# A recommender tower in steps of 256 samples, with two samples in each gram product

## The chip, the cores and the metric

The kernel runs on one core of a Trainium2 chip. The metric is the device time of one execution in microseconds (us). The core's engines work side by side and meet only at semaphores: PE (TensorE, matrix products; the profile shows its weight loads apart, as PEld), DVE (VectorE), ACT (ScalarE), POOL (GpSimd, which here issues the gathers) and SP (SyncE, which issues the plain transfers). Each engine runs its own list of instructions in order.

## What is computed

For each of 2048 samples, 26 table rows of 128 numbers are looked up by their ids; the dot products of all pairs among them and with the dense vector go through three layers.

```python
e = jnp.stack([tbl_0[ids[:, 0]], tbl_1[ids[:, 1]], ..., tbl_25[ids[:, 25]]], axis=1)
sd = jnp.einsum('bfd,bd->bf', e, dense)
ss = jnp.einsum('bfd,bgd->bfg', e, e)
pairs = ss[:, iu, ju]                      # upper triangle, without the diagonal
z = jnp.concatenate([dense, sd, pairs], axis=1)
h = jnp.concatenate([z, dense], axis=1)
h = jnp.maximum(h @ W_top1 + b_top1, 0.0)  # 607 to 512
h = jnp.maximum(h @ W_top2 + b_top2, 0.0)  # 512 to 256
y = h @ W_top3
```

## The kernel before

The samples are 16 tiles of 128. Four tiles make a quad (512 samples), two a duo.

**Two ways to look up.** Eight tables of 1000 rows are held on the chip, as 125 partitions of eight rows, each split into a high and a low part (`split_table`, `set_high`). For them the ids of one table are spread over all partitions by a product with `pick` (`spread_ids`, L433), DVE compares them with the row numbers (`set_pack`, L260: a pack is two of the eight chunks for 512 samples), and PE multiplies the one-hot pack with the table's parts (`lookup`, L447), four products of 512 columns per pack, four packs per table; ACT copies the sum into `vecT` (`drain_sum`, L317). The other 18 tables are gathered from memory: POOL issues one indirect transfer of 128 rows per table and tile (L228), two tables and two tiles to a group, into a ring of six groups. PE transposes a group (`transpose_rows`, L463), ACT copies it into `vecT` (`drain_rows`, L323). POOL may refill a group when the transposes that read it have signalled `vec_filled`.

**Gram.** `vecT` holds, per sample, 27 vectors as columns. `gram` (L473) makes one product per sample, 26 columns held and 26 moving, four samples side by side in four groups of 32 output partitions; half a tile fills a bank. ACT copies it out (`drain_gram`, L332, one copy), DVE transposes blocks and packs the triangle with 26 copies (`turn`, L271, L277). PE transposes the packed pairs (L487), ACT copies them (L340).

**Layers.** Layer 1 (L495 the dense part, L499 the pairs), layer 2 (L509), the last layer (L517), in units that ACT drains with ReLU (L349).

**Order.** The lists of PE and ACT are written out by hand: dictionaries such as `ROWS_AFTER` and `LAYER1_AFTER` say after which of the 32 packs of a quad a unit stands. In the gram stage of a quad its half tiles alternate with the first eight packs of the next quad, and the last three row groups and two transposes of pairs stand between the tiles (`ROWS_AFTER_GRAM`, `PAIRS_AFTER_GRAM`). The layers of a quad stand among the lookups of the next; those of the last quad among and behind its own gram (`last`).

Of the kernel before, what the change touches and what calls it, by code (L numbers as in the profile page):

```python
# [7 lines left out]
BATCH, FEATS, DIM = 2048, 26, 128  # L8
# [4 lines left out]
KT = 3  # L13
KP = PAIRS // KT
TILES = 16
P = 128


def build(nc, dense_t, ids, ids_t, tables, weights, y):
    fp32, fp32r, fp16, i32 = (mybir.dt.float32, mybir.dt.float32r, mybir.dt.float16, mybir.dt.int32)  # L20
    ALU, ACT = mybir.AluOpType, mybir.ActivationFunctionType

    TD, TQ = 2, 4
    DUOS, QUADS = TILES // TD, TILES // TQ
    DS, QS = TD * P, TQ * P
# [6 lines left out]
    assert all(tables[f].shape[0] == RP * c for f, c in zip(ONEHOT, CH)) and NG % 2 == 0  # L32
# [10 lines left out]
    GROUPS = NG // FG  # L43
    ROWS_RING = 6
# [3 lines left out]
    HALF = 16  # L48
    BL = 32
    PAD = BL - GC  # L50
# [6 lines left out]
    ROWS_IN_A = 15  # L57
    ROWS_AFTER, ROWS_AT_FIRST = {}, {}
    for j in range(ROWS_IN_A):
        ROWS_AFTER.setdefault(max(AHEAD, 31 - 23 * (ROWS_IN_A - 1 - j) // 12), []).append(j)  # L60
        ROWS_AT_FIRST.setdefault(max(j, 31 - 5 * (ROWS_IN_A - 1 - j) // 2), []).append(j)
    ROWS_AFTER_GRAM = {0: [15], 1: [16, 17]}
    TURN_AFTER = {3: [0], 5: [1], RING - 1: [2], RING + 1: [3]}
    PAIRS_AFTER_GRAM = {2: 0, 3: 1}
    LAYER1_AFTER = {8: (0, 0), 9: (0, 1), 11: (0, 2), 13: (0, 3), 20: (1, 0), 22: (1, 1), 24: (1, 2), 26: (1, 3)}
    LAYER2_AFTER = {14: (0, 0), 16: (0, 1), 28: (1, 0), 29: (1, 1)}
    LAYER3_AFTER = {17: 0, 31: 1}
    PAIRS_AFTER = {18: 2, 19: 3}

    LAST_HALF = 20  # L70

    VEC_USES = 2 * GROUPS + 2 * TQ

    def rows_at(q, j):
        return VEC_USES * q + {15: 17, 16: 20, 17: 21}.get(j, j)

    def gram_at(q, t, h):
        return VEC_USES * q + {0: 15, 1: 18, 2: 22, 3: 24}[t] + h

# [3 lines left out]
    def pairs_of(c, n):  # L83
        end = PAD + PAIRS - c * (c + 1) // 2
        return slice(end - 1, end - 1 - n if end > n else None, -1)
# [4 lines left out]
    with ctx:  # L90
# [10 lines left out]
        rows = sb("rows", [P, ROWS_RING, FG, TD, DIM])  # L101
        xT = sb("xT", [P, 2, QS])
        vecT = sb("vecT", [P, QS, VECS])
        parts = sb("parts", [RP, PARTS, sum(CH), DIM], fp32r)
        onehot = sb("onehot", [RP, RING, PW, QS], fp32r)
        lines = sb("lines", [65, BATCH], fp16)
        idsT = lines[0:NH, :]
        y_half = [lines[32 * (h + 1):32 * (h + 1) + 1, :].bitcast(fp32) for h in range(2)]
        ids_i = vecT[0:NH, :, :].rearrange("n s v -> n (s v)")[:, 0:BATCH].bitcast(i32)
        pick = sb("pick", [NH, NH, P], fp16)  # L110
        row_f = sb("row_f", [RP, CH_MAX])
        row_i = sb("row_i", [RP, CH_MAX], i32)
        ident = sb("ident", [P, P])

        late_len = max(2 * (PAD + PAIRS) + KT * DS + 3 * BL * GC + (M1 + M2) * DS, (RAWS + HIGHS) * CH_MAX * DIM)
# [10 lines left out]
        pairs = late_view(2 * (PAD + PAIRS)).rearrange("p (t m) -> p t m", t=2)  # L126
# [27 lines left out]
        gathered = [sem(f"gathered{n}") for n in range(ROWS_RING)]  # L154
        ones_set, ident_set, pick_set = sem("ones_set"), sem("ident_set"), sem("pick_set")
# [16 lines left out]
        def _(sp):  # L172
# [12 lines left out]
            def load_x(q):  # L185
                if q >= 2:
                    sp.wait_ge(work_filled, NW * (2 * (q - 2) + 1) + W2)
                sp.dma_start(xT[:, q % 2, :], dense_t[:, q * QS:(q + 1) * QS]).then_inc(x_loaded[q % 2], 16)
# [438 lines left out]
```

## Time and profile before

| | us |
|---|---|
| median of three runs | 578.99 (578.88 to 580.9) |
| the profiled execution | 579.65 |
| its span, first to last instruction | 577.8 |
| PE busy | 379.4 |
| POOL busy | 277.1 |
| DVE busy | 227.0 |
| ACT busy | 178.4 |

The rows come from one profiled execution. The page lists busy time and the waits of each engine and the chain of work that ended last. "remote" or "another core or an unknown queue" as the end of a wait means that the profile sees no instruction that ended just then and could have ended it; "issue" means that the engine waited for nothing that the profile shows. A view of stretches gives the busy time of each engine in cuts of the span, with the number of its instructions in brackets. The ends of matmuls are modelled; their starts are recorded. The granted share of PE's clock stands in the view of stretches: 0.50 is 1.2 GHz and 1.00 is 2.4 GHz.

### The profile page before, as it was taken

How to read it: one execution, taken by the hardware profiler on the slowest of the kernel's cores; microseconds unless marked ns; L12 is line 12 of the kernel's file. 1: busy time of each engine (PE TensorE's matmuls, PEld its weight loads, DVE VectorE, ACT ScalarE, POOL GpSimd, SP SyncE). 2: the span in 40 equal slices, each digit the busy share in tenths (PEclk: the TensorE clock that was granted, in tenths of full speed). 3: DMA queues.
4: the chain of work that ended last, by engine and by line, in shares of the span. 5: the costliest groups of instructions: out<-in, count | busy, mean ns of one | idle time of the engine just before them, and what ended most of it. 6: DMA issues, size and time to landing. Idle time of an engine off the chain costs nothing.

```text
span 577.8 us, 12166 instructions
## 1 busy us (share of the span) xinstructions
PE 379.4 (66%) x5392; PEld 282.8 (49%) x5392; DVE 227.0 (39%) x579; ACT 178.4 (31%) x221; POOL 277.1 (48%) x297
## 2 busy tenths in 40 slices
PE   2651759146479479836587589926666858558886
PEld 0421546135257357614366467714445745347664
DVE  6720858105377242304449134403519335005220
ACT  1320533301134232421215234431215234244332
POOL 7775667632507566752405576662321766720000
PEclk9965689557799799957778879976768969859999
DMA  8531423110101111210101121210100211200000
GB/s 200 132 86 41 147 85 87 42 33 20 39 4 47 41 45 51 64 46 21 30 13 33 41 56 41 65 45 20 29 26 13 53 43 42 54 19 5 5 0 1
DMA packets 11739, 26.93 MB, mean 47 GB/s; under 512 B 5176, under 2 KB 5304, under 8 KB 11552
## 3 DMA queue, kind: packets, MB, share of 16 engines
q0 software_dynamic: 9216, 18.89, 12.5%
q1 hardware_dynamic: 2472, 7.27, 4.6%
q8 instruction: 42, 0.69, 0.5%
q14 instruction: 9, 0.07, 0.0%
HBM read 26.14 MB, written 0.01 MB: 45 GB/s over the span
## 4 chain that ended last, share of the span: by engine, by line
PE 47%; another core or an unknown queue 21%; issue 13%; ACT 13%; POOL 3%; DMA 1%; ACTq 0%
PE sum_bank L447 16%; PE vec_bank L473 11%; ACT vecT L323 7%; PE work_bank L499 6%; PE work_bank L509 5%; PE vec_bank L463 4%; POOL rows L228 3%; ACT vecT L317 3%; PE work_bank L495 2%; ACT late L349 1%; PE id_bank L433 1%; PE work_bank L487 1%; PE work_bank L517 1%; DMA ids_all<-in_ids 1%
## 5 line engine op out<-in xcount | busy, mean ns | idle before, releaser
L228 POOL DMA_INDIRECT rows<-in_tbl,ids_all x288 | 274.3, 952 | 231.9 <-PE vec_bank L463 121.1
L260 DVE TENSOR_TENSOR onehot<-id_bank,row_f 125x1024 fp32r<-125x1024 f32 x128 | 149.6, 1216 | 137.3 <-remote 81.7
L447 PE MATMUL sum_bank<-onehot,parts 125*128 125x512 f32 x512 | 171.0, 469 | 16.7 <-ACT vecT L317 7.2
L447 PEld LDWEIGHTS sum_bank<-onehot,parts 125*128 125x128 f32 x512 | 105.0, 220 | 46.4 <-issue 20.9
L473 PE MATMUL vec_bank<-vecT 128*26 128x26 f32 x4096 | 65.3, 207 | 77.8 <-issue 60.4
L323 ACT COPY vecT<-vec_bank 128x512 f32<-128x512 f32 x72 | 83.8, 1198 | 102.9 <-remote 73.2
L473 PEld LDWEIGHTS vec_bank<-vecT 128*26 128x26 f32 x4096 | 53.7, 121 | 98.2 <-issue 77.3
L271 DVE STREAM_TRANSPOSE late<-late 128x832 f32<-128x832 f32 x16 | 28.9, 1804 | 180.5 <-ACT late L332 180.5
L463 PE MATMUL vec_bank<-ident,rows 128*128 128x128 f32 x288 | 49.1, 301 | 57.6 <-ACT vecT L323 39.8
L463 PEld LDWEIGHTS vec_bank<-ident,rows 128*128 128x128 f32 x288 | 39.0, 156 | 73.9 <-issue 58.7
L332 ACT COPY late<-vec_bank 128x416 f32<-128x416 f32 x32 | 16.2, 508 | 123.5 <-PE vec_bank L473 123.5
L349 ACT ACTIVATE late<-work_bank,w_all 128x256 f32<-128x256 f32 x48 | 22.9, 476 | 94.4 <-remote 35.6
L509 PE MATMUL work_bank<-late,w_all 128*128 128x256 f32 x128 | 35.6, 431 | 19.5 <-ACT late L349 19.5
L499 PE MATMUL work_bank<-late,w_all 117*128 117x256 f32 x192 | 47.5, 381 | 0.7 <-ACT late L340 0.5
L317 ACT COPY vecT<-sum_bank 128x512 f32<-128x512 f32 x32 | 38.3, 1220 | 24.9 <-PE sum_bank L447 16.1
L499 PEld LDWEIGHTS work_bank<-late,w_all 117*128 117x128 f32 x192 | 36.8, 193 | 7.5 <-ACT late L340 1.8
L509 PEld LDWEIGHTS work_bank<-late,w_all 128*128 128x128 f32 x128 | 26.6, 216 | 25.2 <-ACT late L349 21.1
L277 DVE COPY late<-late 128x1 f32<-128x1 f32 (+25 forms) x416 | 33.6, 179 | 1.9 <-DVE late L271 0.5
L495 PE MATMUL work_bank<-xT,w_all 128*128 128x256 f32 x64 | 21.1, 413 | 0.1
L433 PE MATMUL id_bank<-lines,pick 8*128 8x512 f16 x32 | 14.0, 443 | 5.8 <-DVE lines L281 5.8
L517 PE MATMUL work_bank<-late,w_all 128*1 128x256 f32 x32 | 9.2, 408 | 9.9 <-ACT late L349 9.0
L303 ACT CAST parts<-late 125x1024 fp32r<-125x1024 f32 x8 | 8.4, 1047 | 23.2 <-issue 12.0
(23 smaller groups left out, 71.7 us busy)
## 6 DMA issues: line engine op xcount, KB each, us to landing
rows<-in_tbl,ids_all POOLq DMA_INDIRECT x288
late<-in_tbl SPq DMA_DIRECT2D x8, 480.0 KB
w_all<-in_weights SPq DMA_DIRECT2D x1, 1540.0 KB
xT<-in_dense_t SPq DMA_DIRECT2D x4, 256.0 KB
late<-in_weights SPq DMA_DIRECT2D x1, 256.0 KB
ids_all<-in_ids SPq DMA_DIRECT2D x1, 208.0 KB, 3.2
late<-in_tbl SPq DMA_DIRECT2D x8, 20.0 KB
vecT<-in_ids_t SPq DMA_DIRECT2D x1, 64.0 KB
```

The costliest lines, as they stand in the source:

```text
L228: nc.gpsimd.indirect_dma_start(rows[:, g % ROWS_RING, n, t, :], None, tables[f], bass.IndirectOffsetOnAxis(ids_all[:, TD * d + t, f:f + 1], 0)
L260: nc.vector.tensor_tensor(onehot[:, use % RING, :, :], bass.AP(got.tensor, got.offset, [got.ap[0], [0, PW], [1, QS]]), bass.AP(numbers.ten ...
L271: nc.vector.transpose(turned.rearrange("p c i -> p (c i)"), dots[:, tile % 2, :, :].rearrange("p i c -> p c i")).then_inc(tile_turned, 1)
L277: last = nc.vector.tensor_copy(pairs[:, tile % 2, pairs_of(c, c + 1)], turned[:, c, 0:c + 1])
L317: nc.scalar.copy(vecT[:, :, place(ONEHOT[n] + 1)], sum_bank[use % 2][:]).then_inc(sum_drained, 1)
L323: nc.scalar.copy(vecT[:, s0:s0 + DS, low:high_place + 1:high_place - low].rearrange("d s v -> d v s"), vec_bank[use % 2][:].rearrange("d ( ...
L447: last = nc.tensor.matmul(sum_bank[into % 2][:], parts[:, part, CH_AT[n] + c0 + c, :], onehot[:, use % RING, c, :], start=(p % PER == 0 an ...
L463: last = nc.tensor.transpose(vec_bank[into % 2][:, (n * TD + t) * P:(n * TD + t + 1) * P], rows[:, use % ROWS_RING, n, t, :], ident[:])
L473: last = nc.tensor.matmul(vec_bank[into % 2][BL * j:BL * j + GC, i * GC:(i + 1) * GC], vecT[:, s, 0:GC], vecT[:, s, 1:VECS], start=True, s ...
L495: nc.tensor.matmul(out, w1x[:, cols], xT[:, d // 2 % 2, d % 2 * DS:(d % 2 + 1) * DS], start=True, stop=False)
L499: last = nc.tensor.matmul(out, w1p[:, b, cols], pairsT[0:KP, b, :], start=False, stop=(b == KT - 1))
L509: last = nc.tensor.matmul(work_bank[use % 2][:, 0:DS], w2_sb[:, b, m * P:(m + 1) * P], h1[:, b, :], start=(b == 0), stop=(b == M1 - 1))
```

## The change

The quads become eight steps of two tiles (256 samples), and the schedules are written anew for a step of 16 packs. A pack is now four chunks for 256 samples: eight products of 256 columns, two packs per table. The one-hot ring has six packs for eight, and four packs (for eight) of the next step stand in a gram stage. Gathered rows have nine groups of buffers, one for each group of a step; group j of a step is gathered when its transposes of the step before have signalled. No row groups and no transposes of pairs stand in a gram stage any more.

A gram product takes two samples: 64 columns held, 52 moving, two groups of 64 output partitions. Only the two diagonal blocks of each result are used; a bank holds a quarter of a tile, and ACT copies it out in four copies of 32 partitions. `vecT` has 32 columns per sample, five of them set to zero once by DVE. Samples are reordered within a tile on the host to suit. DVE packs the triangle with nine copies that take some unused numbers along; the pairs have 378 places for 351, with zero weights there.

Ids come as 32 lines of 512, a line for two tables and one step; a spread multiplies with one column of `pick`, repeated 128 times, now in fp32r. Layer 1 stands among the next step's lookups; layer 2 and the last layer of a step stand behind the gram of the step after it, around the first row transposes. Results are stored in four transfers for two.

```diff
-KT = 3
-KP = PAIRS // KT
+KT, KP = 3, 126
 TILES = 16
 P = 128
 
 
+def pair_blocks():
+    blocks, at = [], 0
+    for c0, n in [(0, 2)] + [(c, 3) for c in range(2, VECS - 1, 3)]:
+        width = max(c0 + n, 3)
+        blocks.append((c0, n, width, at))
+        at += n * width
+    assert at == KT * KP
+    return blocks
...
+    TD = 2
+    STEPS = TILES // TD
...
-    PER = 4
+    assert all(tables[f].shape[0] == RP * c and c % 2 == 0 for f, c in zip(ONEHOT, CH))
+
+    PER = 2
     PACKS = PER * NH
     PW = CH_MAX // PER
-    assert all(c == CH_MAX for c in CH)
-    RING = 2 * PER
-    AHEAD = 8
+    TWO = 2
+    PAIRED = PER * TWO
+    assert NH % TWO == 0
+    RING = 6
+    AHEAD = 4
...
+    QUARTERS, PART = 4, 8
...
+    ROWS_AT_FIRST = {1: 0, 3: 1, 5: 2, 7: 3, 9: 4, 11: 5, 13: 6, 14: 7, 15: 8}
+    ROWS_AFTER = {4: 1, 5: 2, 7: 3, 9: 4, 10: 5, 12: 6, 14: 7, 15: 8}
+    TURN_AFTER = {RING - 1: 0, RING + 1: 1}
+    PAIRS_AFTER = {5: 0, 7: 1}
+    LAYER1_AFTER = {8: 0, 11: 1, 13: 2, 15: 3}
...
+            for d in range(STEPS):
+                for j in range(GROUPS):
+                    if d:
+                        pool.wait_ge(vec_filled, rows_at(d - 1, j) + 1)
+                    for n, f in enumerate(group(j)):
+                        for t in range(TD):
+                            nc.gpsimd.indirect_dma_start(
+                                rows[:, j, n, t, :], None, tables[f],
+                                bass.IndirectOffsetOnAxis(ids_all[:, TD * d + t, f:f + 1], 0)
+                            ).then_inc(gathered[j], 16)
...
-                for c in range(GC):
-                    last = nc.vector.tensor_copy(pairs[:, tile % 2, pairs_of(c, c + 1)], turned[:, c, 0:c + 1])
+                for c0, n, width, m0 in pair_blocks():
+                    last = nc.vector.tensor_copy(
+                        pairs[:, t, m0:m0 + n * width].rearrange("p (c i) -> p c i", i=width),
+                        turned[:, c0:c0 + n, 0:width])
...
-                nc.scalar.copy(dots[:, tile % 2, h * HALF:(h + 1) * HALF, :],
-                               vec_bank[use % 2][:, 0:HALF * GC].rearrange("p (i f) -> p i f", f=GC)
-                               ).then_inc(vec_drained, 1)
-
-            def drain_pairs(q, t):
-                d, t2 = 2 * q + t // TD, t % TD
-                use = NW * d + t2
+                got = vec_bank[use % 2][:, 0:PART * 2 * GC].rearrange("p (i b f) -> p i b f", b=2, f=GC)
+                for j in range(4):
+                    last = nc.scalar.copy(dots[BL * j:BL * (j + 1), t, k * PART:(k + 1) * PART, :],
+                                          got[BL * j:BL * (j + 1), :, j % 2, :])
+                last.then_inc(vec_drained, 1)
...
+                if pair >= 2:
+                    pe.wait_ge(pack_set, PAIRED * (pair - 1))
+                row = pick[:, pair:pair + 1]
+                nc.tensor.matmul(id_bank[pair % 2][:], bass.AP(row.tensor, row.offset, [row.ap[0], [0, P]]),
+                                 idsT[:], start=True, stop=True).then_inc(id_filled, 1)
...
-                for c in range(PW):
+                for c in range(width):
                     for part in range(PARTS):
-                        last = nc.tensor.matmul(sum_bank[into % 2][:],
+                        last = nc.tensor.matmul(sum_bank[into % 2][:, 0:DS],
                                                 parts[:, part, CH_AT[n] + c0 + c, :], onehot[:, use % RING, c, :],
                                                 start=(p % PER == 0 and c == 0 and part == 0),
-                                                stop=(p % PER == PER - 1 and c == PW - 1 and part == PARTS - 1))
+                                                stop=(p % PER == PER - 1 and c == width - 1 and part == PARTS - 1))
...
-                for i in range(HALF):
-                    for j in range(4):
-                        s = t * P + BL * j + h * HALF + i
-                        last = nc.tensor.matmul(vec_bank[into % 2][BL * j:BL * j + GC, i * GC:(i + 1) * GC],
-                                                vecT[:, s, 0:GC], vecT[:, s, 1:VECS], start=True, stop=True)
+                for i in range(PART):
+                    for g in range(2):
+                        s0 = t * P + 2 * BL * g + 2 * (k * PART + i)
+                        last = nc.tensor.matmul(
+                            vec_bank[into % 2][2 * BL * g:2 * BL * (g + 1), 2 * GC * i:2 * GC * (i + 1)],
+                            vecT[:, s0:s0 + 2, :].rearrange("d s v -> d (s v)"), vecT[:, s0:s0 + 2, 1:VECS],
+                            start=True, stop=True)
...
+                    if d and p == AHEAD - 1:
+                        if d >= 2:
+                            layer2(d - 2, 0)
+                            layer2(d - 2, 1)
+                        transpose_rows(d, 0)
+                        if d >= 2:
+                            layer3(d - 2)
+                    if d == 0 or p >= AHEAD:
+                        table_step(d, p)
+                    rows_after = ROWS_AFTER if d else ROWS_AT_FIRST
+                    if p in rows_after:
+                        transpose_rows(d, rows_after[p])
+                    if d:
+                        mlp(d - 1, p)
+                pe.wait_ge(sum_drained, NH * (d + 1))
+                pe.wait_ge(x_copied, d + 1)
+                pe.wait_ge(pad_set, 1)
+                pe.wait_ge(vec_drained, rows_at(d, GROUPS - 1) + 1)
+                for t in range(TD):
+                    for k in range(QUARTERS):
+                        gram(d, t, k)
+                        if d + 1 < STEPS and k % 2:
+                            table_step(d + 1, 2 * t + k // 2)
+                        if d == STEPS - 1 and t == 0 and k % 2:
+                            layer2(d - 1, k // 2)
+                        if d == STEPS - 1 and t == 1 and k == 1:
+                            layer3(d - 1)
+            for p in range(PACKS):
+                mlp(STEPS - 1, p)
+            for m in range(M2):
+                layer2(STEPS - 1, m)
+            layer3(STEPS - 1)
```

## Rows read from the trace of the kernel before

**Rows 1.** The profile page: its first lines and the chain of waits.
```profile
span 577.8 us, 12166 instructions
...
PE 379.4 (66%) x5392; PEld 282.8 (49%) x5392; DVE 227.0 (39%) x579; ACT 178.4 (31%) x221; POOL 277.1 (48%) x297
...
PE 47%; another core or an unknown queue 21%; issue 13%; ACT 13%; POOL 3%; DMA 1%; ACTq 0%
```

**Rows 2.** Stretches: from:to, length, each engine's busy time (its instructions), clock, DMA.
```profile
6.10:50.60 44.50, 20.01 (x65) 12.04 (x63) 21.11 (x20) 9.71 (x9) 33.86 (x35) 0.82 0.49 123
...
107.80:122.80 15.00, 4.11 (x66) 2.58 (x67) 1.09 (x1) 5.05 (x5) 11.34 (x12) 0.50 0.19 49
...
144.80:154.80 10.00, 2.53 (x65) 1.45 (x63) 4.40 (x29) 1.95 (x2) 7.55 (x8) 0.78 0.18 48
...
154.80:174.00 19.20, 13.84 (x484) 10.89 (x484) 11.49 (x58) 6.34 (x10) 0.00 (x0) 0.85 0.03 7
...
174.00:194.00 20.00, 15.67 (x76) 12.32 (x74) 10.00 (x9) 6.82 (x8) 15.14 (x16) 1.00 0.19 50
...
330.90:345.90 15.00, 11.80 (x40) 8.40 (x41) 5.73 (x5) 5.81 (x8) 11.34 (x12) 0.76 0.19 49
...
509.80:577.80 68.00, 52.13 (x1208) 40.89 (x1208) 15.31 (x108) 25.02 (x41) 0.00 (x0) 0.93 0.02 3
```

**Rows 3.** Timeline of all engines around 193 us: start, length, engine, line.
```profile
189.98 0.60 PE L463 MATMUL vec_bank<-ident,rows 128*128 128x128 f32 x4
...
192.79 0.95 POOL L228 DMA_INDIRECT rows<-in_tbl,ids_all  x1 [0.31 <-issue]
...
196.73 3.49 DVE L260 TENSOR_TENSOR onehot<-id_bank,row_f 125x1024 fp32r<-125x1024 f32 x3 [10.83 <-remote]
...
196.93 0.94 POOL L228 DMA_INDIRECT rows<-in_tbl,ids_all  x1 [3.19 <-remote]
```

**Rows 4.** Waits of POOL: total us, times, longest.
```profile
POOL rows L228 <- PE vec_bank L463: 121.1, 14, 20.1
...
POOL rows L228 <- issue: 79.9, 261, 0.5
...
POOL rows L228 <- remote: 30.0, 12, 3.5
```

**Rows 5.** Groups by line: busy us, mean ns of one, idle before and its releasers.
```profile
L228 POOL DMA_INDIRECT rows<-in_tbl,ids_all x288 | 274.3, 952 | 231.9 <-PE vec_bank L463 121.1 <-issue 79.9 <-remote 30.0
...
L473 PE MATMUL vec_bank<-vecT 128*26 128x26 f32 x4096 | 65.3, 207 | 77.8 <-issue 60.4 <-ACT vecT L317 9.9 <-ACT vecT L323 7.3
...
L332 ACT COPY late<-vec_bank 128x416 f32<-128x416 f32 x32 | 16.2, 508 | 123.5 <-PE vec_bank L473 123.5
...
L340 ACT COPY late<-work_bank 117x384 f32<-117x384 f32 x16 | 8.2, 510 | 7.3 <-PE work_bank L487 7.3
```

**Rows 6.** Timeline without gathers, and two packs of lookups (228.88).
```profile
228.88 2.09 PE L447 MATMUL sum_bank<-onehot,parts 125*128 125x512 f32 x8
...
520.43 1.26 PE L473 MATMUL vec_bank<-vecT 128*26 128x26 f32 x128
...
521.63 0.70 PE L495 MATMUL work_bank<-xT,w_all 128*128 128x256 f32 x2
...
548.68 1.76 DVE L271 STREAM_TRANSPOSE late<-late 128x832 f32<-128x832 f32 x1 [4.70 <-ACT late L332]
...
560.61 0.70 PE L495 MATMUL work_bank<-xT,w_all 128*128 128x256 f32 x2
...
568.75 3.71 PE L509 MATMUL work_bank<-late,w_all 128*128 128x256 f32 x16 [0.66 <-ACT late L349]
```

**Rows 7.** Line of the lookups: ns min/median/max of loads and of matmuls.
```profile
L447 PEld LDWEIGHTS sum_bank<-onehot,parts x512: 186/188/338, 10.4 to 507.6; 125*128 125x128 f32 x171
...
L447 PE MATMUL sum_bank<-onehot,parts x512: 387/397/988, 10.4 to 508.1; 125*128 125x512 f32 x171
```

**Rows 8.** The page's queues: the one that loads code.
```profile
q8 instruction: 42, 0.69, 0.5%
```

More of the change, by code:

```diff
@@ L198, in _ @@
             sp.dma_start(w1x2, weights[:, 0:HID1]).then_inc(w1x2_loaded, 16)
[L199 to L205 removed]
+            for d in range(2, STEPS):
+                load_x(d)
@@ L319, in drain_rows, with copy_x @@
-            def drain_rows(q, j):
-                use, s0 = rows_at(q, j), j // GROUPS * DS
-                low, high_place = (place(GATHERED[FG * (j % GROUPS) + n] + 1) for n in range(FG))
+            def copy_x(d):
+                act.wait_ge(x_loaded[d % 2], 16 * (d // 2 + 1))
+                if d:
+                    act.wait_ge(vec_filled, gram_at(d - 1, TD - 1, QUARTERS - 1) + 1)
+                nc.scalar.copy(vecT[:, :, place(0)].rearrange("d (g i b) -> d g b i", b=2, i=BL),
+                               xT[:, d % 2, :].rearrange("d (g b i) -> d g b i", b=2, i=BL)).then_inc(x_copied, 1)
@@ L322, in drain_rows, with drain_sum @@
+            def drain_sum(d, n):
+                use = NH * d + n
+                act.wait_ge(pack_done, PER * use + PER)
+                nc.scalar.copy(vecT[:, :, place(ONEHOT[n] + 1)], sum_bank[use % 2][:, 0:DS]).then_inc(sum_drained, 1)
+            def drain_rows(d, j):
+                use = rows_at(d, j)
+                spots = [place(f + 1) for f in group(j)]
+                step = spots[1] - spots[0] if len(spots) == 2 else 1
                 act.wait_ge(vec_filled, use + 1)
-                nc.scalar.copy(vecT[:, s0:s0 + DS, low:high_place + 1:high_place - low].rearrange("d s v -> d v s"),
-                               vec_bank[use % 2][:].rearrange("d (v s) -> d v s", v=FG)
+                nc.scalar.copy(vecT[:, :, spots[0]:spots[-1] + 1:step].rearrange("d s v -> d v s"),
+                               vec_bank[use % 2][:, 0:len(spots) * DS].rearrange("d (v s) -> d v s", s=DS)
@@ L425, in _, with spread_ids @@
+            for p in range(PACKS):
+                drain_mlp(STEPS - 1, p)
+            for m in range(M2):
+                drain_unit(STEPS - 1, W2, m, h2, b2_sb)
+            drain_y(STEPS - 1)
         @block.tensor
         def _(pe):
-            def spread_ids(use):
-                q, n = use // NH, use % NH
-                if q >= QUADS:
+            def spread_ids(pair):
+                if pair >= STEPS * NH // TWO:
                     return
-                if use >= 2:
-                    pe.wait_ge(pack_set, PER * (use - 1))
-                nc.tensor.matmul(id_bank[use % 2][:], pick[:, n, :],
-                                 idsT[:, q * QS:(q + 1) * QS], start=True, stop=True).then_inc(id_filled, 1)
@@ L440, in lookup @@
+            def lookup(d, p):
+                n = p // PER
+                width = CH[n] // PER
+                c0 = (p % PER) * width
+                use, into = PACKS * d + p, NH * d + n
+                if d == 0 and p % PER == 0:
                     pe.wait_ge(high_set, n + 1)
@@ L494, in layer1 @@
                 cols, out = slice(m * P, (m + 1) * P), work_bank[use % 2][:, 0:DS]
-                nc.tensor.matmul(out, w1x[:, cols], xT[:, d // 2 % 2, d % 2 * DS:(d % 2 + 1) * DS], start=True, stop=False)
+                nc.tensor.matmul(out, w1x[:, cols], xT[:, d % 2, :], start=True, stop=False)
                 if m == 0:
@@ L598 @@
+            for p in range(PACKS):
+                mlp(STEPS - 1, p)
+            for m in range(M2):
+                layer2(STEPS - 1, m)
+            layer3(STEPS - 1)
 def kernel(**inputs):
```

394 lines of the change are left out of this document (139 added, 255 removed).

## The prediction

> **What bounds the kernel now.** I read the chain of work that ended last first. Its two largest shares that are not work are "another core or an unknown queue" (21%) and "issue" (13%), together 34% of 577.8 us [rows 1]. No engine is the bound: PE, the busiest, is busy for 66%. So the question is what those waits are.
>
> The view of stretches answers it when it is cut where POOL's runs of gathers begin and end. Inside a run PE gets through about 130 instructions (matmuls and weight loads together) and then stands still, whatever they are: 65+63 in 44.5 us of lookups at the start, 65+63 in 10 us of small gram products, 66+67 in 15 us of gram, 76+74 in 20 us of lookups and layers [rows 2]. The poorest run shown has 40+41. In the 19.2 us after one run, with POOL silent, PE makes 484+484. So the number of instructions decides, not their columns or the time. The timeline shows the other half: the transposes of 189.98 us were over by 190.6, but DVE and POOL, which wait for PE's signals, both went on at 196.7 to 196.9, DVE after 10.83 us of idleness, and this is 3 us after POOL's last gather (192.79) [rows 3]. While gathers fly, PE's signals come late; POOL runs out of freed row buffers, stops, and only then do the signals arrive. I call this a freeze, and the gap in POOL a stop. Of POOL's waits, 30.0 us in 12 are such stops (2.5 us each), and 121.1 us in 14 are mostly gram stages, in which no rows come free [rows 4].
>
> So the span is nearly a sum: POOL's gathers, plus the time in which POOL stands. A gather takes 0.952 us and the gap behind it 0.306 (79.9/261) [rows 4, 5]: 288 x 1.258 = 362 us. The first begins at 4.2, and behind the last (its run ends at 509.8) lie 68.0 us [rows 2]. That leaves 577.8 - 4 - 362 - 68 = 144 us of standing before the last gather, spread over some seven pairs of tiles (the gram of the last quad lies behind it): about 20 per pair.
>
> **What stays.** The gathers: 288 of the same size, 36 per step, 45.3 us. DVE's 128 one-hot builds of 1024 elements. The transposes, the layers, the tables' loading. The ring of row buffers grows from 6 groups to 9, but POOL still waits for transposes of the step before, so it stops as soon as it has used what PE has visibly freed.
>
> **Lookups.** 512 matmuls of 512 columns become 1024 of 256. Eight of the old take 2.09 us with the modelled end of 0.39, a pitch of 0.24 [rows 6]; half the columns give 0.12, and a pack of eight then takes 0.96 us as before. The new bound is the weight load: the trace has 188 ns for one, hidden behind those 0.24 us of matmul [rows 7]. What of those 188 ns is latency can't be read. If nothing is hidden beyond the columns, a pair costs up to 0.30; I take 0.12, since with 512 columns it hides fully. The trace thus bounds a pack between 0.96 and 2.4 us. The Trainium skill's page "TensorE: Matmul & The Clock Gate" (Part 3, What overlaps and what doesn't) says that a weight load overlaps a running matmul only if it uses another row group, which lookups never do; the 0.24 us pitch with loads of 0.188 disagrees with that reading. By it a load would stand before each matmul, which the fourth rival prices.
>
> What does change for certain is the count: 16 instructions per pack for 8. A step has 16 x 16 = 256 in lookups, 72 for rows, 8 for ids, 64 + 32 + 8 for the layers and 12 for pairs: 452, where two tiles had 324.
>
> **Gram.** One product now takes two samples: 64 columns held, 52 moving, two column groups instead of four. Since an fp32 product is recorded as two loads and two matmuls (x4096 for 2048 samples [rows 5]), a tile falls from 512 instructions to 256, a step from 1024 to 512. A free half tile takes 1.2 us, from its start to the next line's (520.43 to 521.63) [rows 6]. A new quarter has a quarter of that half's matmuls, so 0.3 us if instructions bound it, and 1.2 if the array does (twice the columns through half as many groups for the same tile). I take 0.9.
>
> **Gram drains.** One copy of 416 elements (508 ns) becomes eight of 208, of 32 partitions each. Copies of 384 and of 416 elements take 510 and 508 ns in the mean, so part of it is fixed [rows 5]. So each new one costs between 0.25 and 0.51; I take 0.33, that is 1.3 per quarter, 10.6 per step. ACT gains some 240 copies or 70 us of work, but beside PE, whose gram stage is eight quarters of 0.9 and four packs of 0.96: 11 us. If a copy costs 0.51, ACT ends last, with 16.
>
> **Turns and ids.** Nine copies for 26 save DVE about 1 us of a turn; DVE is not late except at the end. Ids: 32 products as before, and one more cast. The strided copies of ACT keep their elements, and twice as many sums of half the size add a fixed part each, hidden in ACT. Nothing of this is on the path.
>
> **Layer 2 and last layer moved.** They now stand between a step's gram and its first row transposes, on PE and ACT. POOL needs those transposes: it stands through layer 2, 3.7 us by the row of 16 matmuls [rows 6], and 0.5 for the transposes. In exchange they never wait for ReLU. That hides them only if POOL still had gathers then.
>
> **A step, in order.** At gram start POOL has one freed group (5 us). In that run PE gets two quarters (128 instructions), then freezes. POOL stops (2.7 with the hand-over); then six quarters and four packs, 6 x 0.9 + 4 x 0.96 + 0.3 = 9.5; then layer 2 and the first transposes, 4.2. Now run A: last layer and packs 4 to 7 with their rows and pairs make 110 instructions; rows 0 to 2 come free in time, 15 us of gathers. PE's work is 6 us of it, the rest is freeze. Stop. Run B, 130 instructions: packs 8 to 12, two layer-1 units, rows 3 to 5. Stop. Run C: packs 13 to 15, rows 6 and 7, two layer-1 units. Stop, and the last group goes to the gram. Four stops, 4 x 2.7 + 9.5 + 4.2 = 24.5 us of standing per step, against about 20 before: the doubled lookups bring one more stop per two tiles, and gram's halved instructions give little back, since most of gram runs while POOL stands anyway.
>
> **The ends.** Step 0 has three stops (8 us). When the last gathers are in, during the gram of step 6, there follow: a stop and the rest of that gram and layer 2 (16), step 7's lookup stage without gathers (12 packs 11.5, rows 4, layer 1 four times 1.8 by 560.61 to 568.75 [rows 6], with one last layer and hand-overs, 27), its gram (12), and the tail: drain 1.3, turn 1.8 and 1, pairs 1, then the 17.2 us that lie between 560.61 and the end today [rows 6]: 22. Sum 77 for today's 68.
>
> **Sum.** 4 + 362 + 8 + 6 x 24.5 + 77 = 598 us of span. The profiled run took 579.65 for 577.8 of span, and the median of the runs is 578.99, so 1.2 us are added: **about 599**, 3.5% slower.
>
> **Rivals.** *Instructions in all decide.* Then what counts is that PE's fall from 10,784 to some 7,700: POOL's 144 us of standing shrink by 28%, 40 us, and the longer end gives back 9: 548. For it: gram is frozen inside runs too, 15, 5 and 10 us in the first four tiles. Against it: lookups stand inside the runs, gram mostly outside. One form of it is the loading of code: its queue moved 42 blocks, 0.69 MB in all [rows 8]. The Trainium skill ("Runtime: NRT & Kernel Launch", Instruction fetch mechanics) says that code comes in blocks of 256 instructions ahead of use; by it fewer instructions mean fewer stalls, and the same 548. Against that stand 968 instructions in 19.2 us without gathers [rows 2].
> *The freeze goes by PE's work, not by its instructions.* Then lookups stand as today, 2.5 stops per step: 6 x 1.5 x 2.7 = 24 us less than my sum, 575, nearly no change.
> *The freeze goes away with nine groups of buffers.* POOL then never stands before its last gather at 366, and the end of 77 follows: 443. Against it: 44.5 us of unbroken gathers froze PE all the same [rows 2].
> *The weight load or the drains bind.* A pack of 1.7 us adds 3 us in each gram stage and 9 in step 7, or drains of 0.51 add 4 to 5 us per gram: 30 us more, 628. It decides where a load is not hidden by 0.12 us of matmul, or a 208-element copy costs as much as one of 416.
>
> **How the numbers follow.** Forecast 0.50, own range 570 to 625 (quarters of 0.3 take 4 us from each gram, one stop fewer per step takes 16 in all; ACT-bound quarters add as much). Binding loads or drains 0.14. Instructions in all 0.20, work instead of count 0.11, no freeze 0.05. The range takes in all but the last and the far ends: 540 to 635. A difference under 0.5% can't be told from no change here. Faster by more: 0.20 + 0.05 + half of 0.11 + a little of the forecast's low end, 0.34; slower 0.56; within 0.5%, 0.10.
>
> **What would show it.** Right: in the stretches of gathers PE makes about 130 instructions; some 20 short stops in POOL, of 2.5 to 3 us, beside six long ones of 15 or more that end with the transposes; 75 to 80 us behind the last gather. Wrong: clearly more than 150 instructions per run, stops that are gone, gram stages over in 5 us, or gaps between lookup matmuls of 256 columns well over 0.12 us.

## The result and the profile after

The changed kernel takes **602.1 us** (median of 10 runs, 600.1 to 606.2) beside 577.95 for the kernel before on the same chip: ratio 1.043, 95% interval 1.040 to 1.046. The forecast was 599 us, 3.5% slower. The profiled execution took 602.9 us, its span 601.1. Some executions take longer at a lower granted clock (in one experiment 649.9 us at 0.805 beside 632.8 at 0.837), and every ratio here compares the faster ones alone.

The page of the changed kernel, with the lines that answer to [rows 1, 5, 8]:

```profile
span 601.1 us, 9126 instructions
...
PE 415.5 (69%) x3856; PEld 352.1 (59%) x3856; DVE 213.7 (36%) x309; ACT 235.2 (39%) x481; POOL 276.8 (46%) x295
...
q8 instruction: 31, 0.51, 0.3%
...
PE 52%; another core or an unknown queue 23%; issue 11%; ACT 10%; DVE 3%; DMA 1%; SPq 0%; DVEq 0%; ACTq 0%
...
L432 PEld LDWEIGHTS sum_bank<-onehot,parts 125*128 125x128 f32 x1024 | 148.0, 210 | 54.8 <-issue 49.3
...
L339 ACT COPY late<-vec_bank 32x208 f32<-32x208 f32 x256 | 82.9, 324 | 90.5 <-remote 64.4
```

PE has 2 x 3856 instructions for 2 x 5392 and yet is busy for 36 us longer. The unknown queue still holds 23% of the chain. The waits of POOL, beside [rows 4]:

```profile
POOL rows L225 <- PE vec_bank L448: 127.2, 13, 19.4
POOL rows L225 <- issue: 79.6, 261, 0.3
POOL rows L225 <- remote: 34.7, 13, 3.5
```

The gathers and the gap behind them cost the same as before. What grew are POOL's waits for PE and for "remote", from 151.1 to 161.9 together, and the end behind the last gather, from 68.0 [rows 2] to 79.9 (below): 10.8 and 11.9, the 23 us of the span. Stretches of the changed kernel, cut at the runs of gathers as in [rows 2] (from:to, length, busy us and instructions of PE, loads, DVE, ACT, POOL, granted clock, DMA): the first long run, one whole step from 190.46 to 261.30, and the end.

```profile
10.40:66.70 56.30, 23.14 (x110) 19.44 (x111) 27.73 (x28) 10.52 (x13) 43.11 (x43) 0.68 0.48 132
190.46:205.50 15.04, 8.86 (x65) 7.44 (x63) 6.19 (x6) 4.86 (x7) 11.35 (x12) 0.96 0.19 49
205.50:207.81 2.31, 0.00 (x0) 0.00 (x0) 0.10 (x1) 0.24 (x1) 0.00 (x1) 0.50 0.11 28
207.81:212.80 4.99, 3.83 (x12) 3.30 (x13) 1.13 (x1) 1.58 (x3) 3.78 (x4) 0.50 0.15 39
212.80:214.74 1.94, 1.94 (x11) 1.94 (x11) 1.09 (x1) 0.85 (x2) 0.00 (x1) 0.55 0.12 34
214.74:229.70 14.96, 12.68 (x81) 10.78 (x79) 4.95 (x5) 4.72 (x6) 11.34 (x12) 0.95 0.19 49
229.70:232.30 2.60, 1.26 (x3) 0.94 (x4) 0.23 (x1) 0.42 (x2) 0.03 (x1) 0.50 0.10 25
232.30:242.30 10.00, 6.34 (x65) 4.19 (x63) 2.13 (x2) 2.78 (x5) 7.53 (x8) 0.67 0.22 59
242.30:261.30 19.00, 17.95 (x252) 16.07 (x253) 8.82 (x23) 12.95 (x38) 0.00 (x0) 0.83 0.02 6
521.20:601.10 79.90, 70.15 (x755) 60.13 (x755) 23.03 (x50) 44.49 (x103) 0.00 (x0) 0.93 0.01 2
```

Four runs of gathers (45 us), three stops (2.31, 1.94, 2.60) and a long stand of 19.0, in which the gram is finished: 70.8 us for this step. The first and the last run hold 128 instructions of PE, the third 160; the 56 us of the first long run hold 221. PE's late signals are seen in the timeline of the run at 190 us:

```profile
197.01 0.60 PE L448 MATMUL vec_bank<-ident,rows 128*128 128x128 f32 x4
...
203.34 0.59 ACT L321 COPY vecT<-sum_bank 128x256 f32<-128x256 f32 x1 [7.53 <-remote]
...
207.57 1.03 ACT L328 COPY vecT<-vec_bank 128x512 f32<-128x512 f32 x1 [3.64 <-remote]
...
208.97 2.93 PE L485 MATMUL work_bank<-late,w_all 126*128 126x256 f32 x6 [9.65 <-ACT late L346]
```

The transposes at 197.01 were over by 197.6, but ACT copied their rows at 207.57, 10 us later. In between it waited 7.53 us for a lookup sum whose products were over by 197.2, and then 3.64 us for the rows. The first of these signals came while gathers still flew, the second 2.4 us after the run's last gather had ended (205.16). PE then stood 9.65 us for a copy of ACT, which was late because PE's own signals were. From 195.2 to 221.5 us no block of code was loaded, so PE wasn't waiting for code here.

PE's own work slows down too. In the run at 232.3 us it passes 44 matmuls of the gram in 1.94 us, and the next come one to four at a time, though nothing that the program makes it wait for stands between them:

```profile
237.23 0.21 PE L458 MATMUL vec_bank<-vecT 128*64 128x52 f32 x1 [0.39 <-issue]
...
239.37 0.47 PE L458 MATMUL vec_bank<-vecT 128*64 128x52 f32 x4 [1.10 <-issue]
```

As the ends of matmuls are modelled, the trace doesn't tell whether a late signal is a signal held back or work held back. Pieces of the free part of the next stand, where no gathers run, and the loads of a pack soon after it:

```profile
250.39 2.08 PE L458 MATMUL vec_bank<-vecT 128*64 128x52 f32 x64
251.63 2.68 ACT L339 COPY late<-vec_bank 32x208 f32<-32x208 f32 x8 [0.87 <-PE vec_bank L458]
252.39 1.21 PE L432 MATMUL sum_bank<-onehot,parts 125*128 125x256 f32 x8
...
263.54 1.02 PEld L432 LDWEIGHTS sum_bank<-onehot,parts 125*128 125x128 f32 x8
```

Two quarters of the pair gram take 2.0 us to the next line's start, a quarter's four copies 1.34, a pack of eight 256-column products 1.2 with its modelled end, and its loads 1.02.

### The profile page after: what moved, and what is told of

It reads as the page before. It is cut to its first block, busy times and chain, and to the rows that moved or that the text cites. A ratio compares the mean times of both kernels' runs of the same rounds, so it can differ in the third digit from the quotient of the medians.

```text
span 601.1 us, 9126 instructions
## 1 busy us (share of the span) xinstructions
PE 415.5 (69%) x3856; PEld 352.1 (59%) x3856; DVE 213.7 (36%) x309; ACT 235.2 (39%) x481; POOL 276.8 (46%) x295
## 3 DMA queue, kind: packets, MB, share of 16 engines
q0 software_dynamic: 9216, 18.89, 12.1%
## 4 chain that ended last, share of the span: by engine, by line
PE 52%; another core or an unknown queue 23%; issue 11%; ACT 10%; DVE 3%; DMA 1%; SPq 0%; DVEq 0%; ACTq 0%
PE sum_bank L432 16%; PE vec_bank L458 15%; PE work_bank L485 8%; PE work_bank L495 5%; ACT vecT L328 4%; PE vec_bank L448 3%; PE work_bank L481 2%; ACT vecT L321 2%; DVE onehot L261 2%; ACT late L339 1%; PE work_bank L503 1%; PE id_bank L416 1%; ACT late L355 1%; DMA late<-in_tbl 1%
## 5 line engine op out<-in xcount | busy, mean ns | idle before, releaser
L432 PE MATMUL sum_bank<-onehot,parts 125*128 125x256 f32 x1024 | 175.1, 317 | 37.5 <-issue 30.7
L432 PEld LDWEIGHTS sum_bank<-onehot,parts 125*128 125x128 f32 x1024 | 148.0, 210 | 54.8 <-issue 49.3
L458 PE MATMUL vec_bank<-vecT 128*64 128x52 f32 x2048 | 94.0, 248 | 48.4 <-issue 42.7
L458 PEld LDWEIGHTS vec_bank<-vecT 128*64 128x64 f32 x2048 | 83.0, 163 | 63.1 <-issue 59.6
L339 ACT COPY late<-vec_bank 32x208 f32<-32x208 f32 x256 | 82.9, 324 | 90.5 <-remote 64.4
L485 PE MATMUL work_bank<-late,w_all 126*128 126x256 f32 x192 | 64.9, 479 | 61.7 <-ACT late L346 56.3
L485 PEld LDWEIGHTS work_bank<-late,w_all 126*128 126x128 f32 x192 | 44.4, 238 | 77.1 <-ACT late L346 59.4
L321 ACT COPY vecT<-sum_bank 128x256 f32<-128x256 f32 x64 | 38.1, 619 | 117.8 <-remote 96.1
L416 PE MATMUL id_bank<-idsT,pick 32*128 32x512 f32 x32 | 16.1, 509 | 6.7 <-DVE idsT L286 4.0
L278 DVE COPY late<-late 128x6 f32<-128x6 f32 (+2 forms) x144 | 16.6, 190 | 1.7 <-issue 0.2
```

The source lines that it names most:

```text
L321: nc.scalar.copy(vecT[:, :, place(ONEHOT[n] + 1)], sum_bank[use % 2][:, 0:DS]).then_inc(sum_drained, 1)
L339: last = nc.scalar.copy(dots[BL * j:BL * (j + 1), t, k * PART:(k + 1) * PART, :], got[BL * j:BL * (j + 1), :, j % 2, :])
L432: last = nc.tensor.matmul(sum_bank[into % 2][:, 0:DS], parts[:, part, CH_AT[n] + c0 + c, :], onehot[:, use % RING, c, :], start=(p % PER = ...
L458: last = nc.tensor.matmul(vec_bank[into % 2][2 * BL * g:2 * BL * (g + 1), 2 * GC * i:2 * GC * (i + 1)], vecT[:, s0:s0 + 2, :].rearrange("d ...
L485: last = nc.tensor.matmul(out, w1p[:, b, cols], pairsT[0:KP, b, :], start=False, stop=(b == KT - 1))
```

## The experiments

All times are medians over all runs; the ratio is to the kernel before, run beside on the same chip. That kernel's own median was 573.4 to 578.0 us beside the different experiments, so between them the ratios compare better than the times.

**Rows first.** Undoes one part of the move, on PE and alike on ACT.

```diff
+                        transpose_rows(d, 0)
                         if d >= 2:
                             layer2(d - 2, 0)
                             layer2(d - 2, 1)
-                        transpose_rows(d, 0)
-                        if d >= 2:
                             layer3(d - 2)
```

> Undoes one part of the move: the first row transposes of a step stand ahead of layer 2 of the step before last, not behind it. Theory (the span is POOL's gathers plus the time in which POOL stands; layer 2 is part of each long stand): each of the six or seven long stands of 18.3 us gets 3.5 us shorter, less what 32 more instructions in the next run of gathers give back: 602 falls to 580 to 592. Rival (layer 2 lies beside POOL's path, the stands are set by the drains of the gram): no change, 602.

586.9 us, ratio 1.013 (1.007 to 1.020). The long stand of a step:

```profile
235.40:251.00 15.60, 14.86 (x236) 13.52 (x236) 5.61 (x13) 10.84 (x33) 0.05 (x1) 0.79 0.03 7
```

15.6 for 19.0. The place of layer 2 in front of the first transposes thus costs 15 us of the 24 that the change lost. The other 9 fit the doubled lookups, which no run isolated.

**More instructions in the runs.**

```diff
                 for c in range(width):
                     for part in range(PARTS):
...
+                    if p >= AHEAD and c % 2 == 0 and c < width - 1:
+                        for _ in range(2):
+                            nc.tensor.matmul(sum_bank[into % 2][:, 0:1], ident[0:RP, :], ident[0:RP, RP:RP + 1],
+                                             start=False, stop=False)
```

> Adds to each of the 12 packs that a step looks up while gathers run four products that add a column of zeros (one column each, recorded as 16 instructions per pack, 192 per step; the sums stay the same). Theory (during gathers PE gets only about 130 instructions per run, whatever they are): 192 more make about 1.5 more stops of 2.5 us per step, 27 us, and about 6 us in the last step, which has no gathers: 630 to 640. Rival (PE's work, not its number of instructions, is what freezes): the added work is some 0.5 us per pack beside 9 us of idleness, so only the last step shows it: 605 to 612.

635.8 us, ratio 1.096 (1.086 to 1.106), some 31 us more than the changed kernel by the ratios. One of its runs of gathers and a long stand:

```profile
223.50:233.50 10.00, 9.88 (x75) 9.28 (x75) 2.99 (x3) 3.02 (x4) 7.53 (x8) 1.00 0.18 48
...
252.00:268.70 16.70, 15.86 (x252) 13.88 (x252) 8.87 (x23) 12.96 (x38) 0.00 (x0) 1.00 0.03 6
```

Between these two long stands there are five runs of gathers (15, 5, 10, 10 and 5 us) where there were four: one stop more, as the number has it. A step is 2.8 us longer, and what follows the last gather is 8.5 longer (88.4 for 79.9), where the 192 instructions stand in full. *The freeze goes by PE's work* asked for 605 to 612, and that is out. But it took the added products at some 6 us of work per step where 8.5 was measured, so the run speaks for a count without excluding every form of that rival. Nor is the number fixed: 150 pass here in 10 us.

**Plain loads** of the first 256 rows of each table in place of gathers, which leave out the ids of the gathered tables: first issued by SP, then by POOL in the gathers' own place (the cut below):

```diff
-                            nc.gpsimd.indirect_dma_start(
-                                rows[:, j, n, t, :], None, tables[f],
-                                bass.IndirectOffsetOnAxis(ids_all[:, TD * d + t, f:f + 1], 0)
-                            ).then_inc(gathered[j], 16)
+                            nc.gpsimd.dma_start(rows[:, j, n, t, :], tables[f][P * t:P * (t + 1), :]
+                                                ).then_inc(gathered[j], 16)
```

> POOL's gathers are replaced by plain transfers of the same bytes into the same buffers behind the same waits, issued by SP; they read the first 256 rows of each table, so the ids of the eighteen gathered tables are left out. Theory (PE's signals come late because gathers run): no freeze, the stops are gone and a step is as long as PE's free work, about 45 us: 8 x 45 plus start and tail, 400 to 450. Rival (PE falls behind by itself, by its instructions or by loading its code, and the gathers only stand beside it): PE freezes as before and the time stays above 550.

> The same plain transfers as in the run before (first 256 rows of each table, ids of the gathered tables left out), but issued by POOL behind POOL's own waits, in the place of the gathers. It asks what in a gather delays PE's signals. If it is POOL issuing transfers at all, PE freezes as in the changed kernel and the time stays at 550 to 610. If it is the indirect form (an address per row, worked out by POOL, and its software queue), PE runs free and the time is near the 385 of plain loads by SP, at most 410. I expect the second.

385.3 us by SP, 377.0 by POOL. The page of the second:

```profile
span 375.5 us, 9126 instructions
...
PE 347.7 (93%) x3856; PEld 306.9 (82%) x3856; DVE 213.1 (57%) x309; ACT 236.0 (63%) x481; POOL 156.0 (42%) x295
...
q0 software_dynamic: 9216, 18.89, 17.9%
...
L225 POOL DMA_DIRECT2D rows<-in_tbl x288 | 155.2, 547 | 143.7 <-PE vec_bank L446 135.4
```

The same queue carries the same 9216 packets and 18.89 MB as in the changed kernel, yet PE is busy for 93%. One could object that POOL waits so often here that PE is released in between. The first run answers that, in which POOL issues 64 of the plain transfers without a pause:

```profile
3.70:40.76 37.06, 25.09 (x156) 21.87 (x157) 33.20 (x34) 18.48 (x23) 37.06 (x64) 1.00 0.98 273
```

PE passes 313 instructions in these 37 us, as its lookups become ready, where the 56 us of gathers at the changed kernel's start let 221 pass. So neither the traffic nor POOL as the issuer freezes PE. What is left is the indirect form; whether it is the addresses that come with it or the scattered rows that they fetch, no run separates.

**Gram of single samples** with one copy per quarter, close to the gram before the change (the cut shows PE's part):

```diff
-                    for g in range(2):
-                        s0 = t * P + 2 * BL * g + 2 * (k * PART + i)
+                    for j in range(4):
+                        s0 = t * P + 2 * BL * (j // 2) + 2 * (k * PART + i) + j % 2
                         last = nc.tensor.matmul(
-                            vec_bank[into % 2][2 * BL * g:2 * BL * (g + 1), 2 * GC * i:2 * GC * (i + 1)],
-                            vecT[:, s0:s0 + 2, :].rearrange("d s v -> d (s v)"), vecT[:, s0:s0 + 2, 1:VECS],
-                            start=True, stop=True)
+                            vec_bank[into % 2][BL * j:BL * (j + 1), GC * i:GC * (i + 1)],
+                            vecT[:, s0, :], vecT[:, s0, 1:VECS], start=True, stop=True)
```

> Undoes the pair gram and its four copies per quarter: one product per sample (32 columns held, 26 moving, four column groups), one copy of 128x208 per quarter; 512 more instructions per step. Theory (most of the gram runs while POOL stands and costs there what its array time costs): a free quarter falls from 1.0 to 0.55-0.6 us, one quarter instead of two fits into the run of gathers, so a long stand gets about 2 us shorter, and the last gram and its drains some 4: 583 to 592. Rival (instructions count wherever they are): 512 more per step make it slower by several stops per step, 640 or more.

603.9 us, ratio 1.040 (1.032 to 1.047): neither. Its code queue and the single gram in a free stand:

```profile
q8 instruction: 47, 0.77, 0.5%
```

```profile
250.00 0.59 PE L455 MATMUL vec_bank<-vecT 128*32 128x26 f32 x44 [0.78 <-issue]
251.66 0.84 PE L455 MATMUL vec_bank<-vecT 128*32 128x26 f32 x75
253.82 0.66 PE L455 MATMUL vec_bank<-vecT 128*32 128x26 f32 x53 [1.32 <-issue]
```

The products are nearly as quick as I took them (a quarter of 64 in some 0.7 us, for 0.55 to 0.6), but PE stands 0.8 to 1.3 us in between, waiting for nothing that the profile shows. The trace has a block of code coming in from 251.6 to 252.6, and PE standing from 252.5 to 253.8. That these stands have to do with the loading of code fits, and wasn't shown by a run of its own. The single gram alone in the stand, below, prices the two forms of the gram as a whole.

**No low part.** The inner loop of a pack runs over the high part alone (`range(PARTS)` becomes `range(1)`).

> Leaves out the products with the low part of the table rows: a pack has 4 products instead of 8, so a step's lookups have as many instructions as those of the same samples before the change. Theory (instructions of the runs cost stops): 96 fewer in a step's runs save 0.7 of a stop, 1.9 us, the four packs behind the gram save 0.5 us each, 2.1; seven steps give 28, the last step without gathers 7: 560 to 572. Rival (runs are bound by POOL's pattern of freed buffers, not by PE's count): only the shorter work outside the runs, 2.1 x 7 + 7 = 22: 578 to 585.

583.3 us, ratio 1.016 (1.012 to 1.020), in the rival's range. Yet the stops did fall, as the theory had it: from three per step to one (20 us, 2.8, 25 us). What they saved came back in the stand:

```profile
204.40:207.20 2.80, 1.01 (x4) 0.93 (x4) 1.27 (x2) 0.79 (x2) 0.00 (x0) 0.50 0.09 23
207.20:232.20 25.00, 12.48 (x75) 10.28 (x73) 7.02 (x6) 7.18 (x11) 18.90 (x20) 0.64 0.19 51
232.20:252.20 20.00, 16.86 (x263) 14.95 (x263) 8.49 (x23) 13.25 (x39) 0.02 (x1) 0.81 0.04 12
```

In a run of 25 us PE still passed only 148, among them some 30 of the gram's 256 matmuls, where the changed kernel's run of 10 us has 58. So the stand is 20.0 for 19.0 though its packs are shorter. A stop is thus no pure loss, as I read it: PE catches up in it.

**Gram alone in the stand**, on top of rows first:

```diff
-                    if d == 0 or p >= AHEAD:
-                        table_step(d, p)
+                    table_step(d, p)
...
-                        if d + 1 < STEPS and k % 2:
-                            table_step(d + 1, 2 * t + k // 2)
...
-                for j in range(4):
+                for j in range(2):
                     last = nc.scalar.copy(dots[BL * j:BL * (j + 1), t, k * PART:(k + 1) * PART, :],
...
+                for j in range(2, 4):
+                    last = nc.vector.tensor_copy(dots[BL * j:BL * (j + 1), t, k * PART:(k + 1) * PART, :],
```

> A version made by the theory, on top of the rows put first: what stands in POOL's long stand is made short, everything else goes into the runs. The next step's four packs leave the gram and follow the first row transposes, layer 2 and last layer follow pack 1, the rows of later groups are spread again, and half of a quarter's four copies go from ACT to DVE, so that ACT's 1.3 us per quarter doesn't bind a gram of 1.0. Theory: the long stand falls from some 15 us (rows first) to 2.5 + 6 x 1.0 + 1 = 9.5, 64 more instructions in the runs take back 1.2 per step: seven times 4 less than the 587 of rows first, 555 to 565. Rival (the packs only change place: POOL starves for rows in its runs as long as it stood in the gram): 587 or more.

554.8 us, ratio 0.967 (0.963 to 0.970): faster than both kernels. Its stand:

```profile
407.30:417.90 10.60, 9.47 (x215) 9.12 (x216) 6.04 (x17) 5.30 (x17) 0.00 (x0) 0.77 0.03 8
```

The same with the single gram and its one copy:

> The version with the gram alone in the stand, but with the gram of single samples and its one copy per quarter, in place of the pair gram with copies shared by ACT and DVE: this measures what the pair gram is worth where the gram binds. A single quarter takes 0.6 us when it runs free, but in the run with the single gram PE stood 0.9 to 1.3 us at irregular places, once per some 256 instructions, each time a little after a block of code had landed. With these stands (four per gram) 7 quarters take 4.2 + 4.5 = 8.7 us where the pair gram's six take 6: seven stands of 2.5 us more and the end, 570 to 578. Rival (nothing but the products' time counts): 4.2 for 6 and no wait for drains, 540 to 548.

571.8 us, ratio 0.994 (0.991 to 0.998), as the stands in "issue" had it. Its gram shows them again, up to 2.0 us long:

```profile
432.78 1.43 PE L455 MATMUL vec_bank<-vecT 128*32 128x26 f32 x128 [1.11 <-issue]
...
436.24 1.59 PE L455 MATMUL vec_bank<-vecT 128*32 128x26 f32 x99 [2.02 <-issue]
```

Where the gram binds, the pair gram with its shared copies is worth 17 us.

**What releases PE.** A fill of a spare buffer on POOL, waited out, behind every gather; then the same fill four times behind every second group; then a short one behind every gather (128 elements instead of 448).

```diff
                             ).then_inc(gathered[j], 16)
+                            nc.gpsimd.memset(idle[:], 0.0).then_inc(idle_set, 1)
+                            paused += 1
+                            pool.wait_ge(idle_set, paused)
```

> The changed kernel with a small fill of a spare buffer on POOL behind every gather, some 0.5 us that POOL waits out, so that gathers follow each other at about 1.8 us and not at 1.25. It asks what releases PE. If a short gap between gathers is enough, PE runs free in the runs and the stops vanish: 36 x 1.8 = 65 us and a stand of 17 per step, 8 x 82 less the step without gathers plus its end, about 660. If PE stays frozen until POOL is quiet for some 2 us, a run still holds about 130 to 160 instructions, now over 18 to 22 us, and the stops stay: 7 us more per step, about 710. I expect the second.

> The changed kernel with a pause of some 2.2 us on POOL behind every second group of tables (eight gathers, 10 us), made by four such fills. Theory (a quiet POOL of 2 us releases PE, and what POOL stands is what the span pays): PE works through the whole of each run of 10 us, the runs of 15 us with 6 to 9 us of idle PE are gone, but four pauses of 2.2 take the place of three stops of 2.3, and the last group's rows are no earlier: 2 to 4 us more per step, 610 to 630. Rival (a PE that is never frozen is so much ahead that the long stands shrink): below 590.

> As the run with a gap behind every gather, but the fill is 128 elements, 0.2 us and not 0.5, so gathers follow each other at about 1.43 us. With the long gap POOL never waited for PE, and the time was POOL's: 288 x 1.71 and 52 behind the last gather. If the short gap releases PE as well, the time is 4 + 288 x 1.43 + 52 = 468, at most 490. If PE freezes again (the release needs more than the 0.25 us that are added to a gap of 0.3), the stops come back, and the time is that of the changed kernel plus 6 us per step, 600 to 650.

The long gap: **549.8 us** (two runs), ratio 0.956 (0.947 to 0.964). The pause: 562.7, 0.978 (0.969 to 0.987). The short gap: 608.6, 1.057 (1.051 to 1.063), as its second reading had it. I had expected 710 and 610 to 630 of the first two, and the long gap's other reading, 660, missed as well; for the pause, the rival (a PE that is far ahead, below 590) held. By the ratios they are some 50 and 37 us below the changed kernel, with 142 and 62 us of useless fills added to POOL. POOL's waits and one step of the long gap:

```profile
POOL rows L227 <- POOL idle L231: 76.4, 282, 0.3
...
POOL rows L227 <- PE vec_bank L463: 0.3, 1, 0.3
POOL rows L227 <- PE vec_bank L453: 0.3, 1, 0.3
```

```profile
259.70:321.10 61.40, 49.32 (x483) 42.06 (x483) 24.82 (x36) 28.67 (x59) 51.67 (x72) 0.86 0.16 41
504.10:547.50 43.40, 33.26 (x346) 26.20 (x346) 5.60 (x20) 17.80 (x46) 0.19 (x1) 0.85 0.01 2
```

POOL waits for PE 0.6 us in all. PE passes 966 instructions in 61.4 us of unbroken gathers, the whole step with its gram, and is so little behind at the last gather that 43.4 us follow it, not 79.9. With the short gap:

```profile
125.20:176.90 51.70, 33.43 (x222) 27.56 (x223) 18.20 (x24) 15.63 (x23) 42.06 (x72) 0.83 0.17 48
176.90:196.20 19.30, 18.54 (x260) 16.53 (x260) 9.39 (x24) 13.52 (x38) 0.01 (x1) 0.84 0.02 5
```

The short stops are gone here too, 445 instructions pass in a run of 36 gathers, but the gram stays outside; 51.7 and 19.3 make the step as long as it was. With the pause, the stand falls to 10.3 us:

```profile
296.10:306.40 10.30, 9.49 (x110) 8.03 (x110) 6.56 (x16) 8.02 (x22) 0.00 (x0) 0.98 0.03 9
```

**The kernel before, with the long gap.**

> The kernel before the change, with the long gap (a fill of 448 elements, 0.5 us) behind every gather. It asks what the change is worth where PE is released: the changed kernel with this gap takes 549.8, all of it POOL's, with 964 instructions of PE per 36 gathers. If a gap of 0.5 lets PE pass for good, the kernel before is POOL's as well, 4 + 288 x 1.71 + 45 to 68 behind the last gather: 540 to 563, and the change is worth nothing there. If a gap lets only so many instructions pass (the gap of 0.2 let some 12 per gather pass, the changed kernel needs 27), the kernel before with its 1348 per two tiles, 37 per gather, falls behind and POOL stands again, some 10 us per two tiles: 600 to 630, and halving gram's instructions is what the change is good for.

581.0 us, ratio 0.998 (0.991 to 1.005): between the two. The rows are from an execution of 584.6 us, so they are read for their size only:

```profile
POOL rows L234 <- PE vec_bank L472: 23.2, 5, 9.1
```

```profile
212.50:306.10 93.60, 66.72 (x1188) 47.90 (x1186) 27.78 (x95) 21.34 (x27) 78.94 (x110) 0.74 0.15 42
```

PE passes 2374 instructions beside 55 gathers, 43 each, more than the 37 it needs; so the gap lets no fixed number pass, and the second theory is out. But POOL still waits 23.2 us. Whether its six groups of buffers for nine, or the denser gram, is behind that wasn't tried. With the same gap the changed kernel is at 0.956 / 0.998 = 0.958 of the kernel before.

## Why the forecast held, and where it did not

**Sum.** 69.8 us per step forecast (45.3 + 24.5); the step shown took 70.8, the mean of five 69.8 (a step's first run begins at 121.4 and, five steps on, at 470.3). 77 forecast behind the last gather, 79.9 measured.

**Terms.** A pack was taken as 0.96, and its eight loads run in 1.02. So with loads recorded at 0.21 us a product of 256 columns takes 0.13 for the 0.12 that I took, and the fourth rival is out on that side. The Trainium skill ("TensorE: Matmul & The Clock Gate", Part 3, What overlaps and what doesn't) lets a load overlap a matmul only in another row group; eight loads of 0.21 within 1.02 us beside eight products disagree. The copy was taken as 0.33 and measured 0.324. A quarter was taken as 0.9 and is 1.0. With ACT's 1.34 per quarter between packs, the six long stands became 18.4 to 19.4 us where I had 16.4 (2.7 + 9.5 + 4.2): the mis-sized term, over 2 us per step. On the other side there are three short stops of 2.3, 1.9 and 2.6 for three of 2.7. The errors have opposite signs and met, so the nearness of the sum is in part luck.

**Layer 2** was priced at 3.7 and 0.5 per step on the path; moving it away gave 15 us, some 3 for each of the five long stands before the last gather that hold it. That its 32 instructions then stand in the runs fits the rest.

**The gram's halved instructions** were said to give little back because most of the gram runs while POOL stands. Undoing them changed nothing (604 for 602), but my price for that, 583 to 592, was wrong: a single quarter costs some 0.7 us and its share of the stands in "issue". Where the gram alone fills the stand, the pair gram is worth 17 us. The first rival had a part of the truth here, though not its 548. The Trainium skill ("Runtime: NRT & Kernel Launch", Instruction fetch mechanics) has the crossing of a block of code mostly hidden; the stands of 0.8 to 2.0 us in the single gram, if they are that, disagree.

**The step that failed** is "So the span is nearly a sum: POOL's gathers, plus the time in which POOL stands", with stop, gram and layers priced one by one as if they didn't depend on each other. They do: without low part the stops fell and the stand grew; with pauses POOL paid four times 2.0 us per step and got back three stops and nearly half of the stand; with 0.5 us more behind each gather the stands vanished and the span fell by 54. And "only then do the signals arrive", of a POOL that has stopped, is too strong: with a gap of 0.75 us POOL need not stop at all, and even with 0.3 one signal came at 203.34, while gathers flew. Nor is "about 130 instructions" a rule: the runs of the step shown hold 128, 25, 160 and 128, and the first long one 221, where "clearly more than 150" had been named as a sign of being wrong. The sum came out right because the changed kernel kept POOL's pattern: 20 short stops and six long ones, as forecast.

**The change's sign** hangs on that. Its move of layer 2 lengthened the stand, and its doubled lookups stand in the runs (192 more instructions per step there, and in the last step, cost some 31 us). Where PE is released, the same change is worth 4%.

## What to carry to other kernels

Where one engine's signals come late beside a stream of another's instructions, measure what spacing that stream costs before tuning the order of the work: here 0.5 us of nothing behind each of 288 gathers, 143 us in all, made the kernel 8% faster (ratio 0.956 for 1.043). Cut the trace at the runs of the stream and count the other engine's instructions inside and outside; work with few instructions per us belongs inside, dense work outside. And don't add up stops and stands as independent prices: each is where the other's arrears are worked off.

## What the runs showed of the hardware that I had not expected

Indirect gathers hold back TensorE's signals, and its next instructions with them, and how much depends on the gap between gathers. With 0.30 us (pitch 1.25) some 130 to 160 instructions pass in the changed kernel's runs of 8 and 12 gathers, and 221 beside the 43 of a long one; with 0.46 (pitch 1.44) 445 in 36; with 0.75 (pitch 1.71) 966 in 36, all that a step needs, and 43 per gather in the kernel before. Plain transfers by the same queue at 0.55 us each show none of this (377 us, and 313 instructions beside 64 transfers without a gap). And waiting costs clock: in the stretches from 205.50 to 212.80, behind PE's standstill, the granted clock is 0.50, that is 1.2 GHz; over the whole span it is 0.80 in the changed kernel and 0.99 in the one with plain transfers by POOL.
